# Attention over a memory in 26 key blocks of mostly 512 columns instead of 32 of 400

## The edit

The 12,800 columns are cut into 26 blocks: one of 424 columns, 23 of 512, one of 400 and one of 200. A row of 200 columns can now lie in two blocks. Each block has a list of segments, a row's part in it; tanh, maximum, exponential and pooling run for each segment, 87 in place of 64. A row's first and second part have maxima, sums and pooled memories of their own, which are joined by factors, once for most rows three blocks ahead of the last and once at the end. The first block is made input tile by input tile: the loads of x and Ue come by input tile from two queues, and the first products of all four feature tiles run for one input tile before the next; the queries' products stand ahead of the last input tile. Twelve products of ones are put ahead of them. The last block's scores are made from a high and a low part of all 128 partitions (two products) without the fold. The ring of item slots has six places and five more, each taken over from a buffer of the attention as that ends, in place of seven and three; the early item products are spread to the last block.

```diff
-STEP_ROWS = 2
+BLOCK = 512
+NEAR_ROWS, END_ROWS = 2, 1
 X_SLOTS = 4
+PARTS = 2
+LEAST_NEG = 3.4028234e38
 SIDES = 2
 WIDTH = 512
-RING = 7
+RING = 6
 FILLERS = 2
+EXTRA = 5
...
+    step_cols = [HEAD] + [COLS] * FULL_STEPS + [NEAR, END]
+    STEPS = len(step_cols)
+    step_from = [sum(step_cols[:t]) for t in range(STEPS + 1)]
+    S = step_from[-1] // B
...
+    segments = []
+    for t in range(STEPS):
+        inside = []
+        for row in range(step_from[t] // S, -(-step_from[t + 1] // S)):
+            start, stop = max(row * S, step_from[t]), min((row + 1) * S, step_from[t + 1])
+            inside.append((row, 1 if start > row * S else 0, slice(start - step_from[t], stop - step_from[t])))
+        segments.append(inside)
+    segments_before = [sum(len(inside) for inside in segments[:t]) for t in range(STEPS + 1)]
...
-    early = [c for c in range(CHUNKS) if c not in fillers]
-    late = fillers + early
+    early = [FULL] + [c for c in range(FULL) if c not in fillers]
+    late = fillers + sorted(early)
...
-    step_of = [2 + (n * (STEPS - 5)) // (EARLY - 1) for n in range(EARLY)]
+    step_of = [2 + (n * (STEPS - 3)) // (EARLY - 1) for n in range(EARLY)]
...
+        JOIN_AT = STEPS - 3
+        most = slice(0, step_from[JOIN_AT - 1] // S)
+        rest = slice(most.stop, B)
...
+            for k in range(KT - 1):
+                if k % 2 == 0:
+                    sp.dma_start(x[0][:, k, 0:HEAD], x_head_l[k]).then_inc(x_first_loaded[k], 16)
+                else:
+                    sp.dma_start(ue_raw[:, k], ue_l[:, k]).then_inc(ue_loaded[k], 16)
+            sp.dma_start(cat[:, KT:2 * KT], last_l).then_inc(last_loaded, 16)
+            sp.dma_start(we_raw[:], we_l).then_inc(we_loaded, 16)
+            k = KT - 1
+            sp.dma_start(ue_raw[:, k], ue_l[:, k]).then_inc(ue_loaded[k], 16)
+            sp.dma_start(x[0][:, k, 0:HEAD], x_head_l[k]).then_inc(x_first_loaded[k], 16)
             for n, k in enumerate((slice(0, KT // 2), slice(KT // 2, KT))):
-                sp.dma_start(x[0][:, k], x_l[0, :, k]).then_inc(x_loaded[0] if n else x_first_half, 16)
-            for m in range(1, KT):
-                w = slice(m * P, (m + 1) * P)
-                sp.dma_start(ue_raw[:, :, w], ue_l[:, :, w]).then_inc(ue_loaded[m], 16)
-            sp.dma_start(we_raw[:], we_l).then_inc(we_loaded, 16)
-            sp.dma_start(cat[:, KT:2 * KT], last_l).then_inc(last_loaded, 16)
+                sp.dma_start(x[1][:, k], x_l[0, :, k]).then_inc(x_second_loaded[n], 16)
...
+            for k in range(KT - 1):
+                if k % 2 == 0:
+                    act.dma_start(ue_raw[:, k], ue_l[:, k]).then_inc(ue_loaded[k], 16)
+                else:
+                    act.dma_start(x[0][:, k, 0:HEAD], x_head_l[k]).then_inc(x_first_loaded[k], 16)
...
-                for g in range(STEP_ROWS):
-                    cols = slice(g * S, (g + 1) * S)
-                    row = t * STEP_ROWS + g
-                    nc.scalar.activation(attn[:, cols], score_ps[:, t % 2, cols], ACT.Exp,
-                                         bias=neg_max[:, t % 2, g:g + 1],
-                                         accum_out=denom[:, row:row + 1]).then_inc(attn_made, 1)
+                act.wait_ge(neg_max_made, segments_before[t + 1])
+                if t == STEPS - 1:
+                    act.wait_ge(scores_made, STEPS)
+                elif t >= 1:
+                    act.wait_ge(ctx_made, segments_before[t])
+                for row, part, cols in segments[t]:
+                    nc.scalar.activation(attn_of(t)[:, cols], score_ps[:, t % 2, cols], ACT.Exp,
+                                         bias=neg_max[:, part, row:row + 1],
+                                         accum_out=denom[:, part, row:row + 1]).then_inc(attn_made, 1)
...
-                for g in range(STEP_ROWS):
-                    cols = slice(g * S, (g + 1) * S)
-                    row = t * STEP_ROWS + g
+                for row, _, cols in segments[t]:
                     made = nc.scalar.activation(th[:, m, cols], th[:, m, cols], ACT.Tanh,
                                                 bias=q_t[:, m, row:row + 1])
...
+            def take_last_early():
+                act.wait_ge(products_made, EARLY)
+                c = early[-1]
+                nc.scalar.activation(logits[:, cols_of(c)], logit_ps[:, (EARLY - 1) % 2, 0:widths[c]],
+                                     ACT.Copy).then_inc(logits_out, 1)
...
+            for k in range(KT):
+                split_ue(k)
+                split_first(k)
+            act.wait_ge(ve_loaded, 16)
+            act.wait_ge(seconds_set, 3)
+            act.wait_ge(q_copied, 1)
+            tanh(0, 0)
+            weigh_first(0)
+            split_x(1, 0)
+            split_x(1, 1)
             for m in range(1, KT):
-                split_ue(m)
-            act.wait_ge(ve_loaded, 16)
-            for t in range(STEPS):
-                if t > 0:
-                    lower_weighted(t - 1)
-                if t + 1 < STEPS:
-                    split_x(t + 1, 0)
-                if t > 0:
-                    split_folded(t - 1)
-                if t + 1 < STEPS:
-                    split_x(t + 1, 1)
-                if t == 0:
-                    act.wait_ge(q_copied, 1)
+                tanh(0, m)
+            for t in range(1, STEPS - 1):
+                lower_weighted(t - 1)
+                split_x(t + 1, 0)
+                split_folded(t - 1)
+                split_x(t + 1, 1)
+                if t == JOIN_AT:
+                    weigh_parts(0, most)
                 tanh(t, 0)
                 tanh(t, 1)
                 weigh_first(t)
                 tanh(t, 2)
-                if t > 0:
-                    attention(t - 1)
+                attention(t - 1)
                 tanh(t, 3)
-            lower_weighted(STEPS - 1)
-            split_folded(STEPS - 1)
+            tanh(STEPS - 1, 0)
+            lower_weighted(STEPS - 2)
+            split_folded(STEPS - 2)
+            tanh(STEPS - 1, 1)
+            weigh_first(STEPS - 1)
+            tanh(STEPS - 1, 2)
+            tanh(STEPS - 1, 3)
+            split_end()
+            attention(STEPS - 2)
             attention(STEPS - 1)
+            take_last_early()
+            weigh_parts(1, rest)
...
+            def split_first(k):
+                dve.wait_ge(x_first_hi_made, k + 1)
+                nc.vector.tensor_tensor(x_lo[0][:, k, 0:HEAD], x[0][:, k, 0:HEAD], x_hi[0][:, k, 0:HEAD].bitcast(F32),
+                                        ALU.subtract).then_inc(x_first_lo_made, 1)
...
+            def split_end():
+                dve.wait_ge(folded_hi_made, STEPS)
+                nc.vector.tensor_tensor(end_lo[:], weighted[:, 0:END], end_hi[:].bitcast(F32),
                                         ALU.subtract).then_inc(folded_lo_made, 1)
...
+                for row, part, cols in segments[t]:
+                    nc.vector.tensor_reduce(neg_max[:, part, row:row + 1], score_ps[:, t % 2, cols], AX_X, ALU.max,
+                                            negate=True).then_inc(neg_max_made, 1)
+            def pool_memory(t, inside, tiles=range(KT)):
+                for n in inside:
+                    row, part, cols = segments[t][n]
+                    dve.wait_ge(attn_made, segments_before[t] + n + 1)
+                    for k in tiles:
+                        xs = raw_of(t)[:, k, cols]
+                        pooled = second[:, k, row:row + 1] if part else cat[:, k, row:row + 1]
+                        made = nc.vector.tensor_tensor_reduce(xs, xs, attn_of(t)[:, cols], 1.0, 0.0, ALU.mult,
+                                                              ALU.add, pooled)
+                    if KT - 1 in tiles:
+                        made.then_inc(ctx_made, 1)
...
+            def measure_gaps(rows, ended):
+                dve.wait_ge(neg_max_made, ended)
+                link(nc.vector.tensor_tensor(both_neg_max[:, rows], neg_max[:, 0, rows], neg_max[:, 1, rows], ALU.min))
+                for part in range(PARTS):
+                    nc.vector.tensor_tensor(part_factor[:, part, rows], both_neg_max[:, rows], neg_max[:, part, rows],
+                                            ALU.subtract).then_inc(gaps_made, 1)
+            def join(n, rows, ended):
                 count = rows.stop - rows.start
-                nc.vector.tensor_tensor(cat[:, 0:KT, rows], cat[:, 0:KT, rows],
-                                        denom_rec[:, rows].unsqueeze(1).to_broadcast([P, KT, count]),
-                                        ALU.mult).then_inc(cat_made, 1)
+                dve.wait_ge(part_factor_made, n + 1)
+                dve.wait_ge(attn_made, ended)
+                link(nc.vector.tensor_tensor(denom[:, :, rows], denom[:, :, rows], part_factor[:, :, rows], ALU.mult))
+                link(nc.vector.tensor_tensor(denom_rec[:, rows], denom[:, 0, rows], denom[:, 1, rows], ALU.add))
```

(200 more changed lines are left out.)

177 lines of the change are left out of this document (97 added, 80 removed).

## The program it belongs to

```python
q = last_memory @ We.T                                   # 512 x 512
k = jnp.einsum('bsh,ih->bsi', all_memory, Ue)            # 512 x 200 x 512
score = jnp.einsum('bsh,h->bs', jnp.tanh(q[:, None, :] + k), Ve[0])
attn = jax.nn.softmax(score, axis=1)
ctx = jnp.einsum('bs,bsh->bh', attn, all_memory)
logits = jnp.concatenate([ctx, last_memory], axis=1) @ item_matrix_transpose   # 1024 x 12500
logits = logits.at[rows, mask].set(-1000000000.0)        # 50 items of each row
return jax.nn.softmax(logits, axis=1)
```

## Baseline

| what | value |
|---|---|
| time, median of 3 | 408.34 us (407.55 to 408.37) |
| span of the profiled execution, slowest core | 407.0 us (cores 405.7 to 407.0) |
| PE (TensorE) busy | 381.1 us, 94% |
| DVE (VectorE) busy | 277.0 us, 68% |
| ACT (ScalarE) busy | 236.8 us, 58% |
| chain that ended last: keys' products (L672) | 70% of the span |
| chain: items' products (L701) | 20% |
| idle of TensorE ahead of its first product | 10.9 us |
| tanh of one row's 200 columns (L427) | x256, 391 ns |
| pooling of one row's tile, 200 columns (L543) | x256, 372 ns |
| weighing of one tile, 400 columns (L526) | x96, 633 ns |
| DMA in the last 90 us before the closing stage | nearly always at 9 tenths or more |

### One profiled run, no edit

The page is one execution under the profiler, slowest core; times in us unless marked ns, Lnnn a source line. Parts: engine busy times, 40 slices in busy tenths (PEclk is TensorE's granted clock), DMA queues, the critical chain, the costliest instruction groups (busy, mean ns, idle before and its releaser), DMA issues.

```text
span 407.0 us, 6171 instructions; the slowest of 8 cores (405.7 to 407.0 us)
## 1 busy us (share of the span) xinstructions
PE 381.1 (94%) x2020; PEld 319.4 (78%) x2020; DVE 277.0 (68%) x843; ACT 236.8 (58%) x581; POOL 85.5 (21%) x104
## 2 busy tenths in 40 slices
PE   0999999999999999999999999999999999999960
PEld 0999797997997979979979799799799996333320
DVE  1368867788588585885885858858858988422232
ACT  3367666576576574774774757757757665122232
POOL 3073111011022131220211312212313313111000
PEclk9999999999999999999999999999999999999995
DMA  7999699999995339239239293283293479999808
GB/s 175 318 342 265 182 266 328 324 302 314 313 247 164 84 88 272 90 90 278 83 92 277 84 262 106 82 256 114 81 302 118 127 215 279 295 339 327 301 2 315
DMA packets 20608, 86.47 MB, mean 212 GB/s; under 512 B 5696, under 2 KB 8160, under 8 KB 14176
## 3 DMA queue, kind: packets, MB, share of 16 engines
q1 hardware_dynamic: 17088, 81.67, 65.2%
q0 software_dynamic: 2384, 3.23, 3.2%
q10 hardware_dynamic: 1104, 1.18, 1.0%
HBM read 81.26 MB, written 4.81 MB: 211 GB/s over the span
## 4 chain that ended last, share of the span: by engine, by line
PE 92%; DMA 2%; ACT 2%; DVE 1%; issue 0%; ACTq 0%
PE k_ps L672 70%; PE logit_ps L701 20%; DMA ue_raw<-ue_l 2%; PE score_ps L684 1%; PE logit_ps L711 1%; ACT logits L489 1%; DVE x L543 1%; ACT logits L480 0%; ACTq L493 0%; ACT x_hi L393 0%; DVE logits L623 0%; ACT ue_hi L442 0%; DVE neg_max L535 0%; ACT attn L418 0%; PE score_ps L744 0%
## 5 line engine op out<-in xcount | busy, mean ns | idle before, releaser
L672 PE MATMUL k_ps<-x_hi,ue_hi 128*128 128x400 f32 x512 | 178.4, 348 | 10.9 <-ACT x_hi L393 10.9
L672 PE MATMUL k_ps<-x_lo,ue_hi 128*128 128x400 f32 x512 | 177.7, 347 | 0.0
L672 PE MATMUL k_ps<-x_hi,ue_lo 128*128 128x400 f32 x512 | 177.5, 347 | 0.0
L427 ACT ACTIVATE k_ps<-k_ps,q_t 128x200 f32<-128x200 f32 x256 | 89.2, 391 | 71.5 <-PE k_ps L672 69.8
L672 PEld LDWEIGHTS k_ps<-x_hi,ue_hi 128*128 128x128 f32 x512 | 96.9, 189 | 19.2 <-ACT ue_hi L442 10.9
L526 DVE SCALAR_TENSOR_TENSOR weighted<-k_ps,ve,weighted 128x400 f32<-128x400 f32 x96 | 60.8, 633 | 61.1 <-ACT weighted L436 43.9
L672 PEld LDWEIGHTS k_ps<-x_hi,ue_lo 128*128 128x128 f32 x512 | 97.5, 190 | 0.0
L672 PEld LDWEIGHTS k_ps<-x_lo,ue_hi 128*128 128x128 f32 x512 | 96.9, 189 | 0.0
L353 POOL DMA_INDIRECT mask_bias<-masked_const,where x50 | 52.0, 1041 | 206.7 <-DMA mask_bias<-masked_const,where 200.6
L701 PE MATMUL logit_ps<-items,cat 128*64 128x512 f32 (+1 forms) x416 | 86.9, 569 | 0.5 <-DVE cat L554 0.5
L543 DVE CUSTOM_DVE_ANT_0 x<-x,attn 128x200 f32<-128x200 f32 x256 | 81.2, 372 | 0.7 <-ACT attn L418 0.6
(11 more groups left out here) (62 smaller groups left out, 146.4 us busy)
## 6 DMA issues: line engine op xcount, KB each, us to landing
items<-items_l SPq DMA_DIRECT2D x48, 1024.0 KB, 12.6
x<-x_l SPq DMA_DIRECT2D x31, 800.0 KB, 5.7
probs_out<-logits SPq DMA_DIRECT2D x7, 256.0 KB, 4.4
mask_bias<-logits POOLq DMA_DIRECT2D x1, 1562.5 KB, 16.2
mask_now<-mask_bias POOLq DMA_DIRECT2D x12, 128.0 KB, 5.8
we_raw<-we_l SPq DMA_DIRECT2D x1, 1024.0 KB, 12.7
items<-items_end SPq DMA_DIRECT2D x4, 212.0 KB, 16.2
x<-x_l SPq DMA_DIRECT2D x2, 400.0 KB, 6.0
```

The lines of the kernel that those rows point to most:

```text
L427: made = nc.scalar.activation(th[:, m, cols], th[:, m, cols], ACT.Tanh, bias=q_t[:, m, row:row + 1])
L672: made = nc.tensor.matmul(k_ps[:, m, 0:COLS], weights[:, k, w], moving[:, k], start=(k == 0 and n == 0), stop=(k == KT - 1 and n == 2))
```

## Forecast, written ahead of the run

TensorE was taken to bound the kernel, the keys' products being 70% of the chain. Sum: 408.3 - 4.3 (fewer products) - 3.5 (start) - 1.5 (end) + 1.5 (small waits) = 400.5 us, range 395.5 to 406.

## Measured

Run time went down by 0.88%.

The changed kernel takes 404.67 us (404.47 to 405.16), measured beside 408.11 us for the kernel before: ratio 0.9912, interval 0.9893 to 0.9931. It is 3.4 us faster where 7.8 us were forecast. The ratios leave out one slow execution, of 458.77 us in the first experiment, in which four cores showed a granted clock of 0.81 to 0.87.

The account below looks back on a forecast made before the run.

Parts of the forecast that it names:

- The fixed surplus of each product: Keys' products in the loop: about 15 ns of each is not streaming, so 288 fewer products save 4.3 us.
- Small waits in the loop, 1.5 us: Steps without an item product: more segments load VectorE (10.9 us) and ScalarE (10.2) against TensorE's 11.2, costing some 1.5 us.
- The start, 3.5 us gained: Start of the kernel: earlier begin and slow clock taken up, less idle ahead of block 1; net gain about 3.5 us.
- 2 us for an earlier begin: Start: loads by input tile let TensorE begin some 2 us earlier.
- 2.5 for the slow clock: Start: products of ones take up the slow clock of the first 24 products, 2.5 us more gained.
- 0.5 for the columns that the longer first block does more: First block: it was 24 columns shorter before, worth 0.5 us, set against the wait ahead of block 1.
- 2 for a wait: Ahead of block 1: TensorE idles about 2 us for the first tanh and the split of x behind it.
- The end, 1.5 us gained: End of the attention: an item product of 3.6 us covers the last scores, where TensorE stood still; 1.5 us saved.
- The way to the other side: 23 full blocks: VectorE or ScalarE sets the pace, 0.6 us waiting each, 13.8 us in all; chance of slower 0.07.

Follow-up runs that it names:

- the first experiment: Changed kernel with only the two ScalarE splits of block 1 put ahead of the first block's tanh: 401.76 us, ratio 0.9845 to the kernel before.

## Looking back

### Why the prediction was wrong in its amount, and right in its direction

**The main cause.** The kernel became 3.4 us faster because 1248 products of the keys do the work of 1536, each with about 15 ns beyond its streaming, 5.7 us less in all; it did not become 6 us faster because the new start gave 2.7 us back. With the old start put back and all the rest of the change kept, the kernel took 401.95 us, against 404.67 with the new start and 408.28 before.

**The fixed surplus of each product: right, its size a little small.** It was read as 15 ns from 182 ns at 400 columns, and gives 4.3 us for 288 products fewer. Products of 512 columns took 227 ns, 14 ns over streaming, and with that lower surplus on 1104 of them the saving was 5.7 us. The Trainium skill, in "TensorE: Matmul & The Clock Gate", section "Wait — 56ns, not 53.3ns?", gives a fixed cost for each product that shows only at full clock. The trace agrees in kind: 400 columns started 333 ns apart at 1.2 GHz, which is pure streaming, and 182 ns apart at 2.4 GHz. It disagrees in size: the page has about 2.5 ns, this stream with a new weight for every product shows 14 to 17 at 400 to 512 columns.

**Small waits in the loop, 1.5 us: wrong for the changed kernel, there were none but 0.2 us on one core.** VectorE was estimated at 10.9 us a block and ScalarE at 10.2; they worked 9.3 to 10.3 and 9.0 us of 11.1. Between the second block and the last key the change gained 5.2 us where 4.3 - 1.5 = 2.8 were in the sum. Such a wait came up, though, when only the start was altered: with 28 products of ones in place of 12, TensorE waited 2.1 us on the slowest core, behind VectorE's work of the block in which the rows' parts are joined.

**The start, 3.5 us gained: this is the step that failed.** In place of a gain, the new start cost 2.7 us against the old one. Its terms were 2 us for an earlier begin, 2.5 for the slow clock and 0.5 for the columns that the longer first block does more, less 2 for a wait, which add up to 3.0 and not 3.5. First, TensorE was to begin 2 us earlier. Its first keys began at 7.6 to 11.0 us, against 10.4 to 11.1 before, but on the two cores with the longest spans at 10.3 and 11.0, and these set the time. Second, twelve products of ones were to take up the slow clock. They ended at 5.4 to 6.5 us, on four of the eight cores with not one at full clock; on the slowest core TensorE then stood still for 3.9 us, and the clock was at half for the first eight key products, which started 0.35 us apart in place of 0.19. With 28 ones, which last until the first keys, the kernel took 403.50 us in place of 404.67. Third, the wait ahead of the second block was put at 2 us. The wait was 2.4 us, but the price of its pause was left out: the clock fell to half behind it and 36 products took 10.0 us in place of 8.4. With ten idle products of ones in the pause, and nothing else changed, these products took 8.4 us and the kernel 402.86. With the splits of the second block put ahead of the first tanh, which takes wait and pause away on four of the eight cores, the slowest among them, it took 401.76 us. The Trainium skill states, in "TensorE: Matmul & The Clock Gate", section "What's actually happening", that a gate lowers TensorE's clock when it is idle, and activity raises it again. The granted clock of this trace shows it, 0.77 and then 0.50 right behind the pause. The prediction reckoned with a slow clock at the first products and not behind a pause that the change itself makes.

**The end, 1.5 us gained: right in kind, 1.0 measured on the slowest core.** An item product now covers the last scores, but 0.68 us of standing still is left on this core (none on the other seven), and the last block's scores take two products.

**The way to the other side** (the segments make VectorE or ScalarE the pace, about 412 us) did not come up: no wait of TensorE lies in the 23 full blocks of the changed kernel.

### What to carry to other kernels

A pause of TensorE costs more than its length: put a price on the half clock behind it wherever a change delays one stage for another, here some 1.6 us more for 2.4 us of waiting. Products meant to raise the clock must last until it has risen and reach up to the first real one. Better is to have no pause: moving the work that feeds the next block ahead of work that waits costs no instruction at all, and gave the most here. It must then stand ahead of every other wait too, such as the one for a small load that lands late. Where products stream back to back with new weights each time, longer ones save their fixed surplus, to be read from a run of them in the chain.

### What the runs showed of the hardware

The surplus isn't the same down to short products: 200 columns took (7.51 - 12 x 0.182)/48 = 111 ns, 28 ns over streaming, while 400, 424 and 512 columns show 15, 17 and 14. The queries' products with 64 columns, plain float32 with two records for each, took 3.52/32 = 110 ns a record, so about 110 ns looks like the least for a product with a 128x128 load of its own here; that was not tried by itself.

The same pause doesn't always bring the half clock. With 28 products of ones ahead of the first keys in place of 12, 36 products of the second block took 8.42 to 8.46 us on three cores and 9.8 to 10.1 on the other five, though TensorE had paused for 2.40 to 2.41 us on the three and for 2.37 to 3.64 on the five, for 2.40 on one of them.

In the changed kernel all eight cores had the half clock at the second block (9.98 to 10.08 us for the 36 products). Their spans differ, 398.8 to 402.9 us, roughly with the time at which their first keys begin: 7.6 to 8.1 us on the three cores below 400 us, 9.0 to 11.0 on the five above 401, and the metric takes the last of them. Before, with first keys at 10.4 to 11.1 us, the spans were 405.7 to 407.0. Why the first piece of Ue lands as early as 5.8 us on one core and as late as 8.9 us on another stays open.

The granted clock of a row can stand at 1.00 where products run at half rate: it does so ahead of the first pause in the changed kernel, with 512 columns 0.43 us apart, and in the kernel before, whose first key products of 400 columns start 0.33 us apart. The starts of single products decide there.
